# Four residual graph layers on eight cores: the bias row loaded first, flattening issued by three engines, and separate buffers in the last layer

### What is the reference?

```python
# x: (128, 64, 128), adj: (128, 64, 64)
def _L0_gnn_ref(node_feats, adj_mask, w1, b1, w2, b2):      # two rounds
    h = node_feats
    for l in range(n_layers):
        ai = jnp.einsum('bnd,od->bno', h, w1[l][:, :d])
        aj = jnp.einsum('bnd,od->bno', h, w1[l][:, d:])
        m = jax.nn.relu(ai[:, :, None, :] + aj[:, None, :, :] + b1[l])
        m = jnp.einsum('bijd,od->bijo', m, w2[l]) + b2[l]
        m = m * adj_mask[..., None]
        h = h + m.sum(axis=2)
    return h

def _L3_gnn_ref(X, A, W, b):
    A_hat = A + jnp.eye(N, dtype=A.dtype)
    d_inv_sqrt = (jnp.sum(A_hat, axis=-1) + EPS) ** (-0.5)
    A_norm = d_inv_sqrt[:, :, None] * A_hat * d_inv_sqrt[:, None, :]
    support = jnp.einsum('bnm,bmf->bnf', A_norm, X)
    return jax.nn.relu(jnp.einsum('bnf,of->bno', support, W) + b)

x = _layernorm(x + _L0_gnn_ref(...))
x = _layernorm(x + _L1_gnn_ref(...))      # attention over neighbours
x = _layernorm(x + _L2_gnn_ref(...))      # MLP on pairs, then adjacency sum
x = _layernorm(x + _L3_gnn_ref(...))
```

### What does the change do?

The diff does these things. SP waits for the first bias row (`b1`) before it issues any load after the first weights, and issues the 384 KB load of `x_feats` after the flattening of part 0. ACT issues the flattening of part 1, POOL still that of part 2. ACT's copy of unit 2's transposed features comes after the three window copies. `f_sums` has two sets, by the parity of the step, and `near_base` waits for one join less; for the last POOL pairs of steps both bases are computed ahead of the join. The third group of the last layer has its own PSUM banks (`wide`), its own columns of `s_t` and its own part of `agg`. DVE's work in the last layer stands in another order, and the results that DVE wrote for groups 0 and 1 are written by POOL.

```diff
-        f_sums = sb("f_sums", [P, 3, D])
+        f_sums = sb("f_sums", [P, 2, 3, D])
...
-            return f_sums[:, 0 if l2b(s) else 2, :]
+            return f_sums[:, s % 2, 0 if l2b(s) else 2, :]
...
-            scaled, biased, base = (f_sums[:, k, :] for k in range(3))
-            after(g_eng, near["x_new"], s)
+            scaled, biased, base = (f_sums[:, s % 2, k, :] for k in range(3))
+            after(g_eng, near["x_new"], s - 1)
...
         def near_sp(sp, s):
             after(sp, near["spreaded"], 8 * (s - 1))
-            for part in range(PARTS if s > 0 else PARTS - 1):
+            for part in range(PARTS):
...
+        def l3_at(g):
+
+            return 2 if g == 2 else 0
+
         def l3_gather(pe, g):
...
-            after(pe, l3["gathered_out"], g)
+            if g == 1:
+                pe.wait_ge(l3["gathered_out"], 1)
+            bank = wide[0] if g == 2 else sums_a
...
         def l3_copy(act, g):
             act.wait_ge(l3["gathered"], g + 1)
-            after(act, l3["o_filled"], g)
-            width = P * len(L3_GROUPS[g])
-            nc.scalar.copy(s_t[:, 0:width], sums_a[:, 0:width]).then_inc(l3["gathered_out"], 1)
+            if g == 1:
+                act.wait_ge(l3["o_filled"], 1)
+            width, at = P * len(L3_GROUPS[g]), P * l3_at(g)
+            bank = wide[0] if g == 2 else sums_a
+            nc.scalar.copy(s_t[:, at:at + width], bank[:, 0:width]).then_inc(l3["gathered_out"], 1)
 
         def l3_output(pe, g):
...
-            after(pe, l3["o_sum"], L3_GROUPS[g].start)
+            if g == 1:
+                pe.wait_ge(l3["o_sum"], L3_GROUPS[g].start)
+            bank = wide[1] if g == 2 else proj
...
         def l3_scale(v, g):
 
             v.wait_ge(l3["o_filled"], g + 1)
-            after(v, l3["x_new"], g)
+            if g == 1:
+                v.wait_ge(l3["x_new"], 1)
+            bank = wide[1] if g == 2 else proj
...
+        def l3_result_pool(g_eng, g):
+            g_eng.wait_ge(norm_ready[3][g], 1)
+            for u in L3_GROUPS[g][::2]:
+                nc.gpsimd.tensor_scalar(y[:, u, :], x[:, u, :], node[:, u, RSTD:RSTD + 1], node[:, u, SHIFT:SHIFT + 1],
+                                        ALU.mult, ALU.add).then_inc(l3["y_pool"], 1)
...
             sp.dma_start(w[:, 0:2, :], mats[:, 0:2, :]).then_inc(loaded["w0"], 16)
+            sp.wait_ge(loaded["b1"], 16)
             sp.dma_start(adj_blocks[:, 0:3, :], adj_cross[:, 0:3, :]).then_inc(loaded["blocks_first"], 16)
+            sp.wait_ge(spread_zero, 1)
+            near_flatten(sp, 0, 0, flat[0])
             sp.dma_start(x0_t[:, 2:NU, :], x_feats[:, 2:NU, :]).then_inc(loaded["x_feats"], 16)
             sp.dma_start(block_of[:, :], block_of_d).then_inc(loaded["block_of"], 16)
             sp.dma_start(ident[:, :], ident_d).then_inc(loaded["ident"], 16)
-            sp.wait_ge(spread_zero, 1)
-            near_sp(sp, 0)
             near_sp(sp, 1)
...
-            near_finish(g_eng, NEAR - 2)
+            near_base(g_eng, NEAR - 2)
             near_base(g_eng, NEAR - 1)
+            near_join(g_eng, nc.gpsimd, NEAR - 2)
             l3_stage_pool(g_eng, 1)
             l3_stage_pool(g_eng, 2)
+            l3_result_pool(g_eng, 0)
+            l3_result_pool(g_eng, 1)
...
             norm_rstd(v, 2, 1)
+            near_stats(v, NEAR - 2)
             l3_scale(v, 0)
             near_join_dve(v, NEAR - 1)
-            near_stats(v, NEAR - 2)
             near_stats(v, NEAR - 1)
             norm_var(v, 2, 2)
+            norm_rstd(v, 2, 2)
             l3_take(v, 0)
-            norm_rstd(v, 2, 2)
             norm_var(v, 3, 0)
             l3_scale(v, 1)
             l3_take(v, 1)
             norm_rstd(v, 3, 0)
-            l3_result_dve(v, 0)
+            norm_var(v, 3, 1)
             l3_scale(v, 2)
             l3_take(v, 2)
-            norm_var(v, 3, 1)
             norm_var(v, 3, 2)
             norm_rstd(v, 3, 1)
-            l3_result_dve(v, 1)
             norm_rstd(v, 3, 2)
             l3_result_dve(v, 2)
...
             near_copy_ac(act, 0)
+            act.wait_ge(spread_zero, 1)
+            near_flatten(act, 0, 1, flat[0])
             near_copy_ac(act, 1)
-            near_copy_xt(act, 2)
             for s in range(3):
                 near_window(act, s)
+            near_copy_xt(act, 2)
...
             l3_stage_act(act, 2)
+            l3_copy(act, 2)
             norm_std(act, 3, 0)
-            l3_copy(act, 2)
             l3_result_act(act, 0)
```

More of the change, by code:

```diff
@@ L313, in program @@
                         "turned blocks_out summed sum_out")
-        l3 = sems("l3", "staged xs_in gathered gathered_out o_filled o_sum x_new y_dve y_act")
+        l3 = sems("l3", "staged xs_in gathered gathered_out o_filled o_sum x_new y_dve y_pool y_act")
         stats_done = [[sem(f"stats{n}{g}") for g in range(len(norm_groups(n)))] for n in range(4)]
@@ L709, in near_base @@
                 g_eng.wait_ge(steps, before + 2)
-        def near_finish(g_eng, s):
-            near_base(g_eng, s)
-            near_join(g_eng, nc.gpsimd, s)
         def near_pool(g_eng, s):
@@ L1152, in l3_gather @@
                 pe.wait_ge(loops_in, 1)
-            after(pe, l3["gathered_out"], g)
+            if g == 1:
+                pe.wait_ge(l3["gathered_out"], 1)
+            bank = wide[0] if g == 2 else sums_a
             for n, u in enumerate(L3_GROUPS[g]):
                 pe.wait_ge(l3["staged"], u + 1)
-                m = nc.tensor.matmul(sums_a[:, n * P:(n + 1) * P], xd[:, u, :], adj_loops[:, u, :], start=True, stop=True)
+                m = nc.tensor.matmul(bank[:, n * P:(n + 1) * P], xd[:, u, :], adj_loops[:, u, :], start=True, stop=True)
             m.then_inc(l3["gathered"], 1)
@@ L1167, in l3_output @@
             pe.wait_ge(l2["sum_out"], NG)
-            after(pe, l3["o_sum"], L3_GROUPS[g].start)
+            if g == 1:
+                pe.wait_ge(l3["o_sum"], L3_GROUPS[g].start)
+            bank = wide[1] if g == 2 else proj
             for n in range(len(L3_GROUPS[g])):
-                m = nc.tensor.matmul(proj[:, n * D:(n + 1) * D], s_t[:, n * P:(n + 1) * P], w[:, L3T, :],
+                at = l3_at(g) + n
+                m = nc.tensor.matmul(bank[:, n * D:(n + 1) * D], s_t[:, at * P:(at + 1) * P], w[:, L3T, :],
                                      start=True, stop=True)
@@ L1176, in l3_scale @@
             v.wait_ge(l3["o_filled"], g + 1)
-            after(v, l3["x_new"], g)
+            if g == 1:
+                v.wait_ge(l3["x_new"], 1)
+            bank = wide[1] if g == 2 else proj
             for n, u in enumerate(L3_GROUPS[g]):
-                nc.vector.scalar_tensor_tensor(out=agg[:, n, :], in0=proj[:, n * D:(n + 1) * D],
+                nc.vector.scalar_tensor_tensor(out=agg[:, l3_at(g) + n, :], in0=bank[:, n * D:(n + 1) * D],
                                                scalar=node[:, u, DINV:DINV + 1], in1=rows[:, R_L3B, :],
@@ L1188, in l3_take @@
             v.wait_ge(l3["staged"], of_group.stop)
-            nc.vector.scalar_tensor_tensor(out=x[:, at, :], in0=agg[:, 0:len(of_group), :], scalar=0.0,
+            nc.vector.scalar_tensor_tensor(out=x[:, at, :], in0=agg[:, l3_at(g):l3_at(g) + len(of_group), :], scalar=0.0,
                                            in1=xs3[:, at, :], op0=ALU.max, op1=ALU.add).then_inc(l3["x_new"], 1)
@@ L1252, in _ @@
                 near_sp(sp, s)
-            for g, of_group in enumerate(L3_GROUPS):
-                sp.wait_ge(l3["y_dve"], of_group.stop // 2)
-                sp.wait_ge(l3["y_act"], of_group.stop // 2)
+            for g in range(len(L3_GROUPS)):
+                if g == 2:
+                    sp.wait_ge(l3["y_dve"], 1)
+                else:
+                    sp.wait_ge(l3["y_pool"], 2 + g)
+                sp.wait_ge(l3["y_act"], 2 + g)
                 sp.dma_start(out[:, norm_group(3, g), :], y[:, norm_group(3, g), :]).then_inc(out_done, 16)
@@ L1287, in _ @@
                     scale_w2(g_eng)
-            near_finish(g_eng, NEAR_L0 - 2)
+            near_base(g_eng, NEAR_L0 - 2)
             near_base(g_eng, NEAR_L0 - 1)
+            near_join(g_eng, nc.gpsimd, NEAR_L0 - 2)
             near_select(g_eng, NEAR_L0 - 1)
```

### What does the profiler show before the change?

How to read it: one execution, slowest core, us unless ns; L and a number is a source line. 1 busy time by engine, 2 the same in 40 slices (tenths; PEclk the granted TensorE clock), 3 DMA queues, 4 the chain that set the end, 5 groups by cost and what they waited for, 6 DMA issues and landing times.

```text
span 478.2 us, 7166 instructions; the slowest of 8 cores (475.0 to 478.2 us)
## 1 busy us (share of the span) xinstructions
PE 428.2 (90%) x2578; PEld 157.8 (33%) x2578; DVE 385.3 (81%) x394; ACT 263.3 (55%) x473; POOL 229.0 (48%) x317
## 2 busy tenths in 40 slices
PE   3889999999989799688999899999999998998883
PEld 2233333233323242233233333333333323332342
DVE  5899989989998988969799561887644479999886
ACT  3247665565444266678587486677666633453323
POOL 1678888788862678990023000001024015798451
PEclk9999999999999889799999999999999999999995
DMA  3740000000000000000000000000000000000001
GB/s 99 187 143 12 13 13 10 19 9 12 15 10 1 1 1 1 1 0 1 0 0 1 0 1 1 1 1 0 0 1 11 5 9 10 10 10 16 1 1 44
DMA packets 12489, 8.05 MB, mean 17 GB/s; under 512 B 10272, under 2 KB 11296, under 8 KB 12456
## 3 DMA queue, kind: packets, MB, share of 16 engines
q1 hardware_dynamic: 11672, 6.20, 5.0%
q0 software_dynamic: 352, 1.08, 0.8%
q10 hardware_dynamic: 432, 0.33, 0.3%
HBM read 4.72 MB, written 0.52 MB: 11 GB/s over the span
## 4 chain that ended last, share of the span: by engine, by line
PE 55%; DVE 24%; issue 9%; ACT 6%; POOL 3%; DMA 2%; DVEq 0%; ACTq 0%; POOLq 0%
PE wide L1078 21%; DVE pairs L606 18%; PE sums_b L457 7%; PE wide L410 4%; PE sums_b L1097 3%; PE side L1097 3%; POOL pool_tile L874 3%; PE misc L376 2%; PE sums_b L891 2%; PE misc L374 2%; PE side L891 2%; ACT pool_tile L1085 2%; DMA rows<-in_row_pack 1%; PE side L410 1%; DVE pairs L862 1%
## 5 line engine op out<-in xcount | busy, mean ns | idle before, releaser
L606 DVE TENSOR_TENSOR pairs<-wide,c_neg 128x1024 f32<-128x1024 f32 x130 | 153.3, 1213 | 11.2 <-PE wide L410 10.2
L1078 PE MATMUL wide<-pairs,w 128*128 128x512 f32 x256 | 121.3, 608 | 1.3 <-ACT pairs L1061 1.3
L457 PE MATMUL sums_b<-pairs,windows 128*32 128x512 f32 x768 | 102.9, 609 | 0.9 <-DVE pairs L606 0.7
L1043 DVE TENSOR_TENSOR pairs<-p,q 128x2048 f32<-128x2048 f32 (+1 forms) x33 | 73.5, 2245 | 34.6 <-PE wide L1078 24.6
L1085 ACT ACTIVATE pool_tile<-wide,cols 128x1024 f32<-128x1024 f32 x64 | 71.0, 1115 | 39.5 <-PE wide L1078 39.0
L606 DVE TENSOR_TENSOR pairs<-side,c_neg 128x1024 f32<-128x1024 f32 x46 | 55.9, 1216 | 19.1 <-PE side L410 19.1
L1078 PEld LDWEIGHTS wide<-pairs,w 128*128 128x128 f32 x256 | 45.0, 189 | 69.4 <-issue 64.1
L410 PE MATMUL wide<-spread,sel 64*128 64x512 bf16 x280 | 52.5, 392 | 11.2 <-DVE pairs L606 10.5
L557 ACT ACTIVATE r_sb<-sums_b,block_of 128x128 f32<-128x128 f32 x92 | 26.3, 368 | 48.8 <-PE sums_b L457 48.8
L432 POOL TENSOR_TENSOR pool_tile<-pool_tile,c_pos 128x1024 f32<-128x1024 f32 x16 | 37.9, 2366 | 16.8 <-ACT pool_tile L422 16.6
L862 DVE TENSOR_TENSOR pairs<-p,wide 128x2048 f32<-128x2048 f32 x19 | 42.3, 2276 | 1.0 <-ACT wide L832 1.0
(11 more groups left out here) (199 smaller groups left out, 577.1 us busy)
## 6 DMA issues: line engine op xcount, KB each, us to landing
spread<-parts SPq DMA_DIRECT2D x142, 16.0 KB
w<-in_mats SPq DMA_DIRECT2D x1, 768.0 KB, 10.3
rows<-in_row_pack SPq DMA_DIRECT2D x1, 640.0 KB, 8.9
adj_rows<-in_adj_rows_d POOLq DMA_DIRECT2D x1, 512.0 KB, 5.6
adj_loops<-in_adj_diag POOLq DMA_DIRECT2D x1, 512.0 KB, 6.2
x<-in_x_nodes SPq DMA_DIRECT2D x1, 512.0 KB, 9.9
x_t<-in_x_feats SPq DMA_DIRECT2D x1, 384.0 KB, 7.7
adj_blocks<-in_adj_cross SPq DMA_DIRECT2D x1, 320.0 KB, 5.7
```

The costliest lines, as they stand in the source:

```text
L457: m = nc.tensor.matmul(near_sums[32 * q:32 * q + 32, :], windows[:, s % 4, q, 32 * k:32 * k + 32], pairs[:, pairs_slot(s, k), at * CH:(at ...
L606: nc.vector.tensor_tensor(pairs[:, pairs_slot(s, k), b * 2 * CH:(b + 1) * 2 * CH].rearrange("p (h i d) -> p h i d", h=2, d=D), near_bank(n ...
L1043: nc.vector.tensor_tensor(out_of[:, rows_of], a[:, rows_of], c[:, rows_of], ALU.add) \
L1078: m = nc.tensor.matmul(wide[h][:, c * CH:(c + 1) * CH], w[:, W2C, :], forms[:, form_slot("l2", tile), (2 * h + c) * CH:(2 * h + c + 1) * C ...
```

### How long did it take before?

| what | value |
| --- | --- |
| time, median of 3 | 479.99 us (fastest 479.82) |
| the profiled execution's own time | 480.94 us |
| its span on the slowest core | 478.2 us (cores 475.0 to 478.2) |
| busy: PE, DVE, ACT, POOL | 90%, 81%, 55%, 48% |
| chain that ended last: PE, DVE, issue, ACT, POOL, DMA | 55%, 24%, 9%, 6%, 3%, 2% |
| granted TensorE clock, mean of the slowest core | 0.972 |

### Did it help?

Run time stayed within half a per cent, down by 0.27%.

| | before | after |
| --- | --- | --- |
| median of 21 runs | 480.04 us | 478.91 us |
| ratio of after to before | | 0.9973, 95% interval 0.9964 to 0.9983 |
| profiled execution, its own time / span of its slowest core | 480.94 / 478.2 us | 479.64 / 477.2 us |
| spans of its cores | 475.0 to 478.2 us | 473.8 to 477.2 us |
| granted clock, mean of its slowest core | 0.972 | 0.973 |

The kernel is 1.3 us faster (480.04 x 0.0027; the interval is 0.8 to 1.7 us). The forecast was 2.3 us. All ratios and means over runs leave out the few executions that are over 1.5% slower than the fastest of their kernel (here two of each 21), so the ratio is not quite that of the two medians.

A forecast was written before the change was run, and what follows sets the result against it. The prediction took the change to act only at the two ends, with the stages between paced by PE and DVE. Gains of 1.2 us (start) and 1.1 us (end) sum to 2.3: 479.99 - 2.3 = 477.7 us, range 476.2 to 479.6 us.

The forecast's parts named there:

- the start's term: At the kernel's start: 1.5 us won by the earlier bias row, less 0.3 us for a slower flattening, net 1.2 us.
- Bias row off the path: At the start: bias row lands before ACT's copy, so split, flattening and first spreading move up 8.21 - 6.7 = 1.5 us.
- Flattening beside the features' load: At the start: the 384 KB features' load in flight beside the flattening may lengthen its 2.29 us, estimated at 0.3 us.
- The last layer: At the end: gather 0.85 us earlier, about 0.25 us more from DVE's dropped results and ACT's copy order; 1.1 us.
- Sums in two sets: Bases computed ahead of the join lie off the path, since the last join waits for PE's output about as long: nothing.
- A saving passes through the middle unchanged: Stages between the two ends are paced by PE and DVE; a saving at either end should pass through them unchanged.
- The strongest way to the other side: Features land late behind the flattening; unit 2's projection and the third step's spreading stall PE and DVE some 3 us: 481 us.

### Why was the prediction right in its direction and too large in its size?

The time lies in the forecast range (476.2 to 479.6 us) and moved the forecast way, but by 1.3 us and not 2.3. The main cause of the measured outcome: the rearrangement of the last layer gives the whole gain, and the rearrangement of the first loads (bias row first, flattening issued by three engines, features' load behind part 0) gives nothing. With the last layer's part alone the kernel took 0.9972 of the time before (1.3 us less), as much as the whole change (0.9973); with the loads' part alone it took 1.0025, 1.2 us more, over half of it in the last store, as told below. The forecast had put about half of the gain at each end: that the direction came out right is owed to the end alone, since the start's term had the wrong sign.

**Bias row off the path: right.** The forecast was that the first addition would start at about 6.7 us behind ACT's copy instead of 8.21 us behind the bias row. On the profiled core it started at 6.40 us. Over all cores the move is smaller, from 7.62 to 6.30 us on the mean, because on three cores of the kernel before the addition already started between 6.43 and 7.01 us; the forecast had read only the slowest core.

**Flattening beside the features' load: the term that was mis-sized.** The forecast saw that the 384 KB load of the features would now be in flight beside the flattening and gave it 0.3 us. The flattening grew by 1.66 us on the mean (5.16 us from first addition to first spreading became 6.82); in the chain of the profiled cores the flight of the last part grew from 2.29 to 4.11 us. So the first spreading (PE's first read of the flattened parts) came 0.33 us later, not 1.2 us earlier, on the mean of the cores (13.11 against 12.78 us; three other profiled executions with the start of before had it at 12.41 to 12.72 us). That it is this load, and not the issue from three engines, was shown by moving its one line: issued ahead of the flattening, with the three engines kept, the stretch fell to 5.76 us on the mean. On the core where the load was over first, the last part flew for 2.26 us, and where it was not, for 3.47 us. The kernel then took 0.9960 of the time before. Held until the flattening had landed, the load cost it little (5.39 us, against 5.16 before), but PE then idled 2.61 us for unit 2's features, and the time was 0.9987.

The Trainium skill, "DMA: Bandwidth & Descriptors", section "Issuing engines are not separate DMA queues", says that transfers issued by ScalarE, SyncE and GpSimd run on the same 16 DMA engines and interleave. The trace agrees: POOL's 16 KB transfers took 4.0 us to land beside SP's load and 2.2 us without it (3.6 to 4.2 and 2.1 to 2.3 us over the cores). The same page's section "Queues, rings and completion order" says that each DMA engine takes turns between its queues a packet at a time; no run here separates that from other ways of sharing.

**The last layer: right in its mechanism, slightly too small.** The forecast was that the third group's factors, computed ahead of group 0's take, let the staging start 1.4 us earlier and, behind PE's output of group 1, the gather 0.85 us earlier, with 0.25 us more from the results that DVE gives up: 1.1 us. Counted from DVE's first selection for the last unit (L651), the staging came 1.08 us earlier, the gather 1.11 us, and the last result 1.24 us on the slowest cores, 1.35 us on the mean. The gather beat its forecast because it did not wait for all of the 1.22 us that the profile gives PE's output of group 1: it started 1.02 us behind that output's start (467.58 and 468.60 us). Behind the gather only 0.13 us more was won. But that rests on the results being off DVE: starting from the last layer's part alone, with only the factors put back behind the take the stretch from that selection to the last result grew by 0.79 us, and with only the results put back on DVE by 0.58 us, over double the 0.25 us that the forecast gave them. Once the staging is early, the chain of the end runs through DVE, and each of its operations counts.

**Sums in two sets: forecast as nothing, the last join up to 0.3 us earlier on some cores.** The forecast put nothing on the bases computed ahead of the join, since the last join (L675) waits for PE's output about as long. Before, it waited for POOL's sum on every core, and came 3.65 to 3.70 us behind the first selection. After, it waits for PE's output (L480), which starts at 2.80 us. On the three cores where TensorE's granted clock stayed at 1.00, which is 2.4 GHz, through it, it took 0.49 us, and the join came at 3.40 us. On the slowest core the clock had fallen to 0.50, which is 1.2 GHz, at 2.76 us, behind the matmuls of L472 and L474; the output took 0.79 us and nothing was gained. The last result followed: it came 11.9 us behind the first selection with the join at 3.40 us, and 12.2 us with the join at 3.70 us. No run had the two sets taken back alone.

**A saving passes through the middle unchanged: held only within noise.** Between first spreading and last selection the cores of one execution differ by 2.7 us in after (446.13 to 448.88 us), the three longest all at a mean granted clock of 0.973. This is more than either end moved. By the means over the cores the change gives 0.33 us at the start and -1.35 us at the end, together -1.0 us. The mean span of the 8 cores fell by 0.7 us in the profiled executions (476.06 to 475.40 us), while the time, which is that of the slowest core, fell by 1.3 us, with an interval of 0.8 to 1.7. Why the slowest core gained more than the mean is not shown.

**The strongest way to the other side**, features too late for unit 2 and 3 us lost, did not happen: they landed at 12.3 us and the projection at 15.9 us found them there. It did happen in part when the load was held longer: PE idled 2.61 us, and the stretch behind the first spreading was 0.65 us longer on the mean of the cores.

### What carries over to other kernels?

When a large load is moved out of the way of one small transfer, look at which small transfer it now flies beside: here 1.3 us won at the bias row were paid back with 1.7 us at the flattening, and the better place was the gap between them. Read the start of every core, not of the slowest alone, since the wait that ends last there differs from core to core. At the end of a kernel, put the operations that release another engine ahead of long ones that release nobody, and give the plain writes to the idle engine.

### What did the runs show of the hardware?

A last store can be held up by an instruction fetch: with the loads' part alone it took 3.57 us from the start of the last result to the end instead of 2.71 us. On all 8 cores an 8 KB instruction packet of 0.3 to 0.9 us lay in it, and the last packets of the store began within 0.01 us of that packet's end. With the last layer's part added to the very same loads the packet came 1.7 us or more behind the store, which took 2.74 us. The parts of a change can thus fail to add up by nearly 1 us. No run moved the packet alone.

POOL and DVE slowed each other in the last layer. POOL's two staging operations for the third group took 0.88 us in all in the kernel before; in after (L1140) they overlap DVE's take, which adds the residual (L1198), and took 1.39 us:

```profile
467.77 1.39 POOL L1140 TENSOR_SCALAR xs<-x,node 128x128 f32<-128x128 f32 x2 [2.66 <-DVE node L763]
467.88 0.69 DVE L1198 SCALAR_TENSOR_TENSOR x<-agg,xs 128x512 f32<-128x512 f32 x1
...
471.75 0.88 POOL L1213 TENSOR_SCALAR x<-x,node 128x128 f32<-128x128 f32 x2 [2.58 <-DVE node L763]
...
472.33 0.57 DVE L1198 SCALAR_TENSOR_TENSOR x<-agg,xs 128x256 f32<-128x256 f32 x1
```

The 256-element take took 0.43 us without POOL's results beside it, so the results on POOL cost DVE some 0.14 us of what they freed. Two runs tie each lengthening to its overlap, on all 8 cores. With the results put back on DVE the take beside them fell from 0.56 or 0.57 to 0.42 or 0.43 us, while the first staging operation, still beside a take, stayed at 0.95 or 0.96 us. With the factors late no staging lay beside a take, and that operation was back at 0.45 us.

The Trainium skill, "SBUF — State Buffer", section "Terms", says that DVE and GpSimd share a pair of ports that one instruction holds to its end while the other waits. The trace agrees in that one of the two was held up in each overlap. It does not agree that the wait is always for the whole of it: the take at 472.33 us overlapped POOL's result, which ended at 472.63 us, by 0.30 us and lost 0.14 us.
